# Layer norms in four groups of two chunks, statistics and normalisation in one pipeline, inverse deviations from Ln and Exp

**Profiler page.** How to read it: one execution, slowest core, us unless ns; L and a number is a source line. 1 busy time by engine, 2 the same in 40 slices (tenths; PEclk the granted TensorE clock), 3 DMA queues, 4 the chain that set the end, 5 groups by cost and what they waited for, 6 DMA issues and landing times. The chain is left out here.

```text
span 2276.0 us, 42708 instructions
## 1 busy us (share of the span) xinstructions
PE 2093.1 (92%) x15799; PEld 1750.9 (77%) x15863; DVE 1758.9 (77%) x2965; ACT 1633.2 (72%) x4051; POOL 1003.0 (44%) x690
## 2 busy tenths in 40 slices
PE   5699999999999999999999995799998789999877
PEld 2599999999989999999999981577775457777634
DVE  3777777777787778777777874899995569999656
ACT  2477777777777777777777772599996349999832
POOL 3444444444444444444444444355552115555410
PEclk9799999999999999999999996799999899999989
DMA  5010001100011110011000012011110001111000
GB/s 180 20 18 15 11 15 27 23 16 15 15 20 24 17 15 15 15 27 23 15 12 15 20 29 102 19 32 32 30 29 13 0 14 30 30 29 34 18 1 37
DMA packets 96220, 59.91 MB, mean 26 GB/s; under 512 B 71202, under 2 KB 79820, under 8 KB 95444
## 3 DMA queue, kind: packets, MB, share of 16 engines
q1 hardware_dynamic: 96020, 57.25, 10.7%
HBM read 34.16 MB, written 6.55 MB: 18 GB/s over the span
## 5 line engine op out<-in xcount | busy, mean ns | idle before, releaser
L788 DVE TENSOR_TENSOR plA<-turned,phA 128x512 fp32r<-128x512 f32 (+3 forms) x512 | 285.2, 583 | 243.5 <-ACT phA L698 243.2
L846 POOL TENSOR_TENSOR qh<-qf,zero 128x512 fp32r<-128x512 f32 x130 | 135.1, 1039 | 619.5 <-DVE qf L748 619.5
L684 ACT ACTIVATE p32A<-scA,nm 128x896 f32<-128x896 f32 (+3 forms) x257 | 245.6, 956 | 223.5 <-DVE nm L775 222.7
L698 ACT ACTIVATE phA<-turned 128x512 fp32r<-128x512 f32 (+3 forms) x512 | 251.0, 516 | 70.3 <-PE turned L538 70.3
L775 DVE TENSOR_REDUCE nm<-scA 128x1 f32<-128x896 f32 (+3 forms) x257 | 261.2, 1016 | 9.2 <-PE scA L526 9.2
L538 PE MATMUL turned<-ident,p32A 128*128 128x128 f32 x1664 | 243.9, 275 | 0.0
L1151 ACT ACTIVATE pb_l<-s_ps_l,nm_l,r_l 128x128 f32<-128x128 f32 x512 | 228.6, 468 | 13.2 <-DVE nm_l L1294 11.0
L550 PE MATMUL po<-phA,vhl 128*128 128x256 f32 (+1 forms) x902 | 220.5, 282 | 0.0
L1339 POOL TENSOR_TENSOR pb_l<-pb_l,rs_l 128x512 f32<-128x512 f32 x128 | 160.3, 1252 | 128.8 <-DVE rs_l L1300 128.8
L551 PE MATMUL po<-plA,vhl 128*128 128x256 f32 (+1 forms) x902 | 213.5, 282 | 0.0
L538 PEld LDWEIGHTS turned<-ident,p32A 128*128 128x128 f32 x1664 | 181.4, 141 | 16.9 <-issue 16.9
(11 more groups left out here) (215 smaller groups left out, 6272.4 us busy)
## 6 DMA issues: line engine op xcount, KB each, us to landing
rb<-denominators SPq DMA_DIRECT2D x64, 256.0 KB, 4.3
vs_l<-v_l SPq DMA_DIRECT2D x126, 128.0 KB, 2.3
split_weights<-whl SPq DMA_DIRECT2D x2, 2048.0 KB, 7.0
wts<-split_weights SPq DMA_DIRECT2D x10, 384.0 KB, 4.1
X<-in_xT_dram SPq DMA_DIRECT2D x1, 2048.0 KB
tab_of<-in_rot_dram SPq DMA_DIRECT2D x2, 1024.0 KB
out_dram<-X SPq DMA_DIRECT2D x4, 512.0 KB
w<-in_qkv_dram SPq DMA_DIRECT2D x1, 1536.0 KB, 7.5
```

Of the source, the lines that this page charges most:

```text
L684: act.activation(p32[s][u % 2][:, 0:w], sc[s][:, 0:w], ACT.Exp, bias=nm[:, s, u % 2:u % 2 + 1], accum_out=den[:, e, t:t + 1]).then_inc(exp ...
L698: act.activation(half_block(ph, t, j0, j1), src, ACT.Copy).then_inc(ph_ready, 1)
L788: dve.tensor_tensor(half_block(pl, t, j0, j1), src, half_block(ph, t, j0, j1).bitcast(F32), ALU.subtract).then_inc(pl_ready, 1)
```

**Starting point.**

| what | us |
|---|---|
| time, median of 3 runs (2278.75 to 2279.95) | 2279.81 |
| the profiled execution's own time | 2277.82 |
| its span in the profile | 2276.0 |
| busy PE / DVE / ACT / POOL | 2093.1 / 1758.9 / 1633.2 / 1003.0 |
| mean granted TensorE clock, share of full speed | 0.965 |
| first deviation of `ln1` / last work of its chunks (L243) begins | 38.6 / 75.9 |
| last deviation of `ln2` / its last write to Z begins | 1400.0 / 1433.8 |
| last deviation of `ln31` / its last part of HL on DVE begins | 2175.9 / 2197.4 |

**Task.**

```python
def _layernorm(x, axis=-1, eps=1e-05):
    m = jnp.mean(x, axis=axis, keepdims=True)
    v = jnp.var(x, axis=axis, keepdims=True)
    return (x - m) / jnp.sqrt(v + eps)

h = _layernorm(x) * (1 + ca) + sa
x = x + ga * _L0_attn_ref(h, ...)      # 16 heads of causal attention over 1024 tokens
h = _layernorm(x) * (1 + cb) + sb
x = x + gb * _L0_ffn_ref(h, ...)       # two layers: local attention in windows, then
                                       # layer norm, matmul, gated gelu, matmul
```

**Change tried.** The variances now go by groups of two chunks into two PSUM tiles of two rows. The loops of statistics and of normalisation are one loop of N + 4 steps, in which normalisation runs four chunks behind. Sqrt, reciprocal and copy are replaced by Ln and two Exp on ScalarE, per group. The final scale and shift of `ln2` moves from VectorE to ScalarE. ScalarE's table set is loaded once at the start of each layer norm. In the extra work of `ln1` and `ln2` nothing is edited, only its place in the queues.

```diff
@@ -172,6 +172,7 @@
 
 
     N = B * S // CH
+    GROUP, LAG = 2, 4
     LOW_BY_DVE = (3, N - 1)
     with ExitStack() as ctx:
         sb = lambda n, s, d=F32: ctx.enter_context(nc.sbuf_tensor(f"{name}_{n}", s, d))
@@ -179,16 +180,16 @@
         sem = ctx.enter_context(semaphores(nc, f"_{name}"))
         dev = sb("dev", [P, N, CH])
         sq = sb("sq", [P, 2, CH])
-        sd = sb("sd", [N, CH])
-        rstd = sb("rstd", [N, CH])
-        rstd_h, rstd_l = sb("rstd_h", [N, CH], F32R), sb("rstd_l", [N, CH], F32R)
+        lv = sb("lv", [GROUP, CH])
+        rstd = sb("rstd", [GROUP, CH])
+        rstd_h, rstd_l = sb("rstd_h", [GROUP, 2, CH], F32R), sb("rstd_l", [GROUP, CH], F32R)
         meanp = [ps(f"meanp{k}", [P, CH]) for k in range(2)]
-        varp = ps("varp", [P, CH])
+        varp = [ps(f"varp{k}", [P, CH]) for k in range(2)]
         rb = [ps(f"rb{k}", [P, CH]) for k in range(2)]
-        mean_ready, dev_ready, sq_ready, sq_used, var_ready = (
-            sem("mean_ready"), sem("dev_ready"), sem("sq_ready"), sem("sq_used"), sem("var_ready"))
-        sd_ready, rstd_ready, rb_ready, norm_ready, mod_ready, hi_ready = (
-            sem("sd_ready"), sem("rstd_ready"), sem("rb_ready"), sem("norm_ready"), sem("mod_ready"), sem("hi_ready"))
+        mean_ready, dev_ready, sq_ready, var_ready = (
+            sem("mean_ready"), sem("dev_ready"), sem("sq_ready"), sem("var_ready"))
+        lv_ready, rstd_ready, low_ready, rb_ready, norm_ready, mod_ready, hi_ready = (
+            sem("lv_ready"), sem("rstd_ready"), sem("low_ready"), sem("rb_ready"), sem("norm_ready"), sem("mod_ready"), sem("hi_ready"))
         block = ctx.enter_context(nc.Block())
 
         if meanwhile:
@@ -200,72 +201,112 @@
 
         @block.tensor
         def _(pe):
-            for n in range(N + 1):
+            for n in range(N + LAG):
                 if n < N:
                     if n >= 2:
                         pe.wait_ge(dev_ready, n - 1)
                     pe.matmul(meanp[n % 2][:, :], m.mean[:, :], src(n), start=True, stop=True).then_inc(mean_ready, 1)
-                if n >= 1:
+                if 1 <= n <= N:
+                    k, g = (n - 1) % GROUP, (n - 1) // GROUP
                     pe.wait_ge(sq_ready, n)
-
-                    mm = pe.matmul(varp[0:N, :], m.oneh[:, n - 1, :], sq[:, (n - 1) % 2, :],
-                                   start=(n == 1), stop=(n == N))
-                    mm.then_inc(sq_used, 1)
-            pe.wait_ge(rstd_ready, 3)
-            for n in range(N):
-                if n >= 2:
-                    pe.wait_ge(norm_ready, n - 1)
-                pe.matmul(rb[n % 2][:, :], m.sel[:, n, :], rstd_h[:, :], start=True, stop=False)
-                pe.matmul(rb[n % 2][:, :], m.sel[:, n, :], rstd_l[:, :], start=False, stop=True).then_inc(rb_ready, 1)
+                    if k == 0 and g >= 2:
+                        pe.wait_ge(lv_ready, g - 1)
+
+                    pe.matmul(varp[g % 2][0:GROUP, :], m.oneh[:, k, 0:GROUP], sq[:, (n - 1) % 2, :],
+                              start=(k == 0), stop=(k == GROUP - 1)).then_inc(var_ready, 1)
+                if n >= LAG:
+                    k = n - LAG
+                    g = k // GROUP
+                    pe.wait_ge(low_ready, g + 1)
+                    if k >= 2:
+                        pe.wait_ge(norm_ready, k - 1)
+                    pick = m.sel[0:GROUP, k % GROUP, :]
+                    pe.matmul(rb[k % 2][:, :], pick, rstd_h[:, g % 2, :], start=True, stop=False)
+                    pe.matmul(rb[k % 2][:, :], pick, rstd_l[:, :], start=False, stop=True).then_inc(rb_ready, 1)
 
         @block.vector
         def _(dve):
+            def deviation(n):
+                dve.wait_ge(mean_ready, n + 1)
+                dve.tensor_tensor(dev[:, n, :], src(n), meanp[n % 2][:, :], ALU.subtract).then_inc(dev_ready, 1)
+
+            def low_of_rstd(g):
+                dve.wait_ge(rstd_ready, 2 * g + 2)
+                if g >= 1:
+                    dve.wait_ge(rb_ready, GROUP * g)
+                dve.tensor_tensor(rstd_l[:, :], rstd[:, :], rstd_h[:, g % 2, :].bitcast(F32), ALU.subtract)\
+                   .then_inc(low_ready, 1)
+
+            def low_of_dst(k):
+                dve.wait_ge(hi_ready, k + 1)
+                dve.tensor_tensor(m.HL[:, k, :], dev[:, k, :], m.HH[:, k, :].bitcast(F32), ALU.subtract)
+
+            def normalise(n):
+                dve.wait_ge(rb_ready, n + 1)
+                dve.tensor_tensor(dev[:, n, :], dev[:, n, :], rb[n % 2][:, :], ALU.mult).then_inc(norm_ready, 1)
+                if dst == "split":
+                    dve.wait_ge(norm_ready, n + 1)
+                    dve.tensor_scalar(dev[:, n, :], dev[:, n, :], scale(n), shift(n), ALU.mult, ALU.add).then_inc(mod_ready, 1)
+
             if dst == "Z":
                 dve.memset(m.Z3[64:P, :, 0:1], 0.0)
-            for n in range(N):
-                dve.wait_ge(mean_ready, n + 1)
-                dve.tensor_tensor(dev[:, n, :], src(n), meanp[n % 2][:, :], ALU.subtract).then_inc(dev_ready, 1)
-            dve.wait_ge(sd_ready, 1)
-            dve.reciprocal(rstd[:, :], sd[:, :]).then_inc(rstd_ready, 1)
-            dve.wait_ge(rstd_ready, 1)
-            dve.tensor_copy(rstd_h[:, :], rstd[:, :]).then_inc(rstd_ready, 1)
-            dve.wait_ge(rstd_ready, 2)
-            dve.tensor_tensor(rstd_l[:, :], rstd[:, :], rstd_h[:, :].bitcast(F32), ALU.subtract).then_inc(rstd_ready, 1)
-            for n in range(N):
-                dve.wait_ge(rb_ready, n + 1)
-                dve.tensor_tensor(dev[:, n, :], dev[:, n, :], rb[n % 2][:, :], ALU.mult).then_inc(norm_ready, 1)
-                dve.wait_ge(norm_ready, n + 1)
+            for n in range(N + LAG):
+                if n < N:
+                    deviation(n)
+                if n >= LAG - 1 and (n - LAG + 1) % GROUP == 0 and n - LAG + 1 < N:
+                    low_of_rstd((n - LAG + 1) // GROUP)
+                if n >= LAG:
+                    normalise(n - LAG)
+                    if dst == "split" and n - LAG - 1 in LOW_BY_DVE:
+                        low_of_dst(n - LAG - 1)
+            if dst == "split" and N - 1 in LOW_BY_DVE:
+                low_of_dst(N - 1)
+            if meanwhile:
+                meanwhile["vector"](dve)
+
+        @block.scalar
+        def _(act):
+            def squares(n):
+                act.wait_ge(dev_ready, n + 1)
+                if n >= 2:
+                    act.wait_ge(var_ready, n - 1)
+                act.activation(sq[:, n % 2, :], dev[:, n, :], ACT.Square).then_inc(sq_ready, 1)
+
+            def inverse_deviation(g):
+
+                act.wait_ge(var_ready, GROUP * g + GROUP)
+                act.activation(lv[:, :], varp[g % 2][0:GROUP, :], ACT.Ln, bias=m.eps[0:GROUP, :]).then_inc(lv_ready, 1)
+                act.wait_ge(lv_ready, g + 1)
+                if g >= 2:
+                    act.wait_ge(rb_ready, GROUP * (g - 1))
+                act.activation(rstd_h[:, g % 2, :], lv[:, :], ACT.Exp, scale=-0.5).then_inc(rstd_ready, 1)
+                if g >= 1:
+                    act.wait_ge(low_ready, g)
+                act.activation(rstd[:, :], lv[:, :], ACT.Exp, scale=-0.5).then_inc(rstd_ready, 1)
+
+            def finish(n):
                 if dst == "split":
-                    dve.tensor_scalar(dev[:, n, :], dev[:, n, :], scale(n), shift(n), ALU.mult, ALU.add).then_inc(mod_ready, 1)
-                    if n - 1 in LOW_BY_DVE or n in LOW_BY_DVE and n == N - 1:
-                        k = n if n == N - 1 else n - 1
-                        dve.wait_ge(hi_ready, k + 1)
-                        dve.tensor_tensor(m.HL[:, k, :], dev[:, k, :], m.HH[:, k, :].bitcast(F32), ALU.subtract)
+                    act.wait_ge(mod_ready, n + 1)
+                    act.activation(m.HH[:, n, :], dev[:, n, :], ACT.Copy).then_inc(hi_ready, 1)
                 else:
                     b, c = n // 2, CH * (n % 2)
-                    for lo, o in ((0, 0), (64, 1)):
-                        dve.tensor_scalar(m.Z3[lo:lo + 64, b, c + o:c + o + CH], dev[lo:lo + 64, n, :],
-                                          scale(n)[lo:lo + 64], shift(n)[lo:lo + 64], ALU.mult, ALU.add)
-            if meanwhile:
-                meanwhile["vector"](dve)
-
-        @block.scalar
-        def _(act):
-            for n in range(N):
-                act.wait_ge(dev_ready, n + 1)
-                if n >= 2:
-                    act.wait_ge(sq_used, n - 1)
-                act.activation(sq[:, n % 2, :], dev[:, n, :], ACT.Square).then_inc(sq_ready, 1)
-                if meanwhile:
-                    meanwhile["between"](act, n)
-            act.wait_ge(sq_used, N)
-            act.activation(sd[:, :], varp[0:N, :], ACT.Sqrt, bias=m.eps[0:N, :]).then_inc(sd_ready, 1)
+                    act.wait_ge(norm_ready, n + 1)
+                    for rows, o in ((slice(0, 64), 0), (slice(64, P), 1)):
```

(44 more changed lines are left out.)

**Forecast.** Layer norms were taken as blocks nothing else overlaps, so time saved inside comes off the end. Gains of 8 + 8 + 7 + 4 = 27 us gave 2253 us, range 2244 to 2264 us.

**Outcome.** The edit saved 1.0% of the run time.

| kernel | median us | range | ratio to before, 95% interval |
|---|---|---|---|
| before | 2279.28 | 2275.84 to 2279.95, 4 runs | 1 |
| after | 2255.50 | 2253.62 to 2257.54, 4 runs | 0.9899 [0.9882, 0.9916] |

The change takes 23.8 us off, about 1%. The profiled execution of after took 2255.16 us, its span is 2253.2 us.

The account below looks back on a forecast made before the run.

Parts of the forecast that it names:

- The last two layer norms give 8 us each: Last two layer norms: overlapping statistics with normalisation and dropping the reciprocal cuts 37 us to about 29, 8 us each.
- The walk through the queues: Last layer norm: normalisation starts after about 10.5 us, four shared steps take 2.6 us each, the tail 8.4 us.
- The second gives 7 us: Second layer norm: Z writes move to ScalarE, needing some 29 us; GpSimd's low parts, some 13 us, end it; 7 us gained.
- The first gives 4 us: First layer norm: copies in the loop delay ScalarE, GpSimd's later subtractions slow VectorE's scale and shift; 4 us gained.
- The sum, 27 us: All four layer norms: gains of 8 + 8 + 7 + 4 = 27 us.
- The way to a slower kernel: Four layer norms: Ln and Exp swap tables, eight 1.28 us loads each, 41 us, giving 2294 us; slower by over 0.2%: 0.04.

**Why the prediction was right, and where one term was off.**

The prediction was 2253 us, with a range from 2244 to 2264 us; measured were 2255.50 us, 23.8 us below before. The main cause, as forecast, is that statistics and normalisation now run at the same time, which they can because the inverse deviation no longer takes VectorE's time. Before the change TensorE was busy for 15.1 of the 16.1 us of statistics in the last layer norm, and VectorE for 12.3 of the 13.3 us of normalisation behind them. With the overlap taken away and the groups, Ln, Exp and the writes to Z kept, the kernel took 2266.49 us, a ratio of 0.9958 to before, against 0.9899 with it: about 13 of the 24 us, or 10 us by the stretches of the profiles. With only Ln and Exp in place of Sqrt, reciprocal and copy, and no overlap, it took 2269.12 us, 0.9963: about 8 us. With the overlap but Sqrt and reciprocal it took 2302.25 us, 1.0117: 25 us slower than before. So the parts do not simply add up: the overlap needs Ln and Exp on ScalarE to pay at all.

- *The last two layer norms give 8 us each.* They gave 7.8 us each, 38.4 to 30.6 and 37.9 to 30.1 us. The walk through the queues held step by step: normalisation starts after 10.5 us (measured 10.3), shared steps of 2.6 us (2.7: the first and the fifth normalisation start 10.9 us apart), a tail of 8.4 us (8.2). Ln took 0.66 and the two Exp 0.63 and 0.61 us for 2 rows, near the 0.68 us of the Sqrt on 8 rows.
- *The second gives 7 us, with GpSimd's low parts of the weights as its new end.* It gave 7.5 us, 52.4 to 44.9 us, of which about 1 us is luck: in the profile before, this layer norm began at TensorE's low clock (0.50 over 2 us), after the change at 1.00. ScalarE's last write to Z ended 30.4 us after the first matmul (29 were forecast), GpSimd's chain 12.2 us later (13). That the writes moved to ScalarE is little of it: with them back on VectorE the kernel took 2255.73 us. GpSimd's chain then starts earlier and VectorE's writes end the stage, and the time is the same within the noise.
- *The first gives 4 us, since copies on ScalarE inside the loop make GpSimd's subtractions start later, and these slow VectorE's scale and shift.* This term was mis-sized: it gave 2.5 us, 47.5 to 45.0 us. The mechanism was right. The subtractions for the keys started 15.6 us after the first matmul before the change and 17.8 us after it. Before, they ran beside VectorE's reciprocal, which took 3.34 us as elsewhere, and its copy, 1.36 us in place of 0.41. Now they and the ones behind them for HL meet six operations of VectorE whose operands lie in SBUF alone: 10.8 us in sum, 1.41 to 2.16 us each, where they take 0.55 or 0.68 us alone, 3.7 us in sum. Those that read PSUM stayed at 0.67 to 0.69 us. With the subtractions for the keys left out this layer norm took 39.2 us in the profile, a gain of 8.3 us like that of the others; the kernel's 2252.30 us are not clear of noise. A further 0.4 us of the miss lies behind the layer norm: VectorE's last low part comes 2.9 us sooner, but from there to the next stage's first matmul, which waits for its weights from memory, it took 8.5 us in place of 8.1.
- *The sum, 27 us.* The four stretches gave 25.6 us, and the profiled run of after lost 2.8 us in the stages between, which the change does not touch. That is within the 4 us by which runs of the kernel before differ, and it was not followed up.
- *The way to a slower kernel, tables swapped at each use,* did not occur: the trace has four table loads in the layer norms, one at the start of each, and none between Ln and Exp. By the Trainium skill, "ScalarE: Activation LUTs", section "Table sets: the hidden batching unit", Ln and Exp lie in one set and need one load; the trace agrees, with 1.28 us once in a layer norm.

On the ports the Trainium skill, "GPSIMD Engine Reference", section "1. Specifications", says that GpSimd shares its SBUF interfaces with VectorE, which contends in a 2-port mode or with two SBUF inputs. The trace agrees for two SBUF inputs: a subtraction of two SBUF tiles went from 0.68 to 2.16 us, and the product with a PSUM tile stayed at 0.67 us. A scale and shift of one SBUF tile went from 0.55 to 1.86 us; no row tells in which mode it ran.

**What to carry to other kernels.**

Where a stage has a serial middle between two loops, ask first which engine makes the middle, and put it on one that neither loop fills: with the overlap in place the kernel was 25 us slower than before with four reciprocals of 3.3 us on VectorE in each layer norm, and 24 us faster with Ln and Exp on ScalarE. What the overlap itself is worth comes from two loops that each fill another engine. An operation on 2 rows costs as much as on 8, so each group pays the whole price again. A bound worked out by walking the engines' queues with durations from rows was within 0.3 us for the two layer norms where nothing else ran, and off by 1.5 us in the first, where GpSimd worked on the side. And a stretch compared between two single profiles can hold 1 or 2 us that no edit made; TensorE's clock at its start is worth a look first.

**What the runs showed of the hardware.**

The reciprocal of fp32 took 3.33 us for 2 x 512 and 3.34 us for 8 x 512, five times a subtraction of the same shape (0.68 us).

The same layer norm begins at either level of TensorE's clock, by chance as far as these traces tell. In the last one of after the granted clock was 1.00 of 2.4 GHz over the first 2 us (first line); in the kernel without GpSimd's subtractions for the keys it was 0.61 in the same place and 0.54 over the next 2 us, near the 1.2 GHz level, though the last 4 us ahead of it had run at 1.00 in both:

```profile
2145.80:2147.80 2.00, 1.94 (x4) 0.63 (x4) 0.71 (x2) 1.39 (x2) 0.00 (x0) 1.00 0.00 0
2142.20:2144.20 2.00, 2.00 (x3) 0.92 (x4) 0.37 (x1) 1.23 (x1) 0.00 (x0) 0.61 0.00 0
2144.20:2146.20 2.00, 2.00 (x4) 0.09 (x2) 0.98 (x2) 0.63 (x1) 0.00 (x0) 0.54 0.00 0
```

That layer norm took 32.0 us there and 30.1 us in after, though its code is the same. Of these 1.9 us 1.0 are there by the fifth deviation, which starts 9.6 us after the first matmul in place of 8.7. In the second layer norm the clock was 0.50 over the first 2 us in the kernel before, with Ln and Exp alone, with the overlap and reciprocals, and with the writes to Z on VectorE, and 1.00 in the other three; so a difference of 1 us there between two profiles need not be the work of an edit.
